# Gradient loop with tokens turned early and 64-column gradient products; first stage's products as pairs on quarters

### What does this kernel compute?

```python
xc = patches @ W.T + b                                  # tokens, 64 features
x = (xc - mean) / sqrt(var + eps)                       # layer norm over features
keys, values = x @ Wk, x @ Wv
alr = sigmoid(x @ Wlr + blr) * MAX_ALR                  # a learning rate per token
a1 = keys + silu(keys @ Ws[0] + bs[0])
preds = a1 + silu(a1 @ Ws[1] + bs[1])
loss = sum(mean((preds - values) ** 2, -1) * alr)
gWs, gbs = grad(loss)(Ws, bs)
nWs = p * (1 - LR * WD) - LR * g / (sqrt(g * g) + EPS)  # for each p, g of weights and biases
```

### What does the change do?

- First stage: the two products of a group are each made of two 64x64 matmuls, `other_half` for the centring and `same_half` for the variances; `w_tok` is no longer block diagonal.
- Loop, TensorE: the tokens of group g are turned before layer 2's products, not after; layer 2's gradient is turned after them; layer 1's gradient, then the silu, is turned ahead of `gradient`, which is now last.
- `gradient` has 64 columns in each matmul, 48 of them for a group of 512 in place of 32 with 128. The product of silu and layer 1's gradient, which nothing used, is left out. Of layer 1's, even and odd tiles gather in two quarters, and a 128-row `wk_twice` adds them.
- VectorE: the error comes before layer 1's weighted rows, and the next group's `slope1` after `add_gradient`. ScalarE: the token rows come before layer 2's curves.
- Of the eleven high and low parts, three stay in the loop; eight follow it.

```diff
@@ -204,7 +204,7 @@
         gsum = sb("gsum", [128, 2 * D])
         gparts = sb("gparts", [128, 2, 2 * D])
-        wk_less0 = sb("wk_less0", [128, 2 * D])
+        wk_less0, wk_twice = [sb(n, [128, 2 * D]) for n in ("wk_less0", "wk_twice")]
         own = sb("own", [128, OWN * TOK])
...
@@ -235,8 +235,7 @@
         wide = lambda name: first(name, [128, WIDE])
         fraw = first("fraw", [128, F_ALL])
-        w_tok = first("w_tok", [128, 128])[:]
-        w_z1, w_kw1, w_kmv, w_w1t, w_turn = [first(n, [128, D])[:] for n in ("w_z1", "w_kw1", "w_kmv", "w_w1t", "w_turn")]
+        w_tok, w_z1, w_kw1, w_kmv, w_w1t, w_turn = [first(n, [128, D])[:] for n in ("w_tok", "w_z1", "w_kw1", "w_kmv", "w_w1t", "w_turn")]
         w_w1 = fraw[:, F_W1:F_W1 + D]
         halves = [slice(a, a + D) for a in (0, D)]
...
@@ -518,6 +517,8 @@
...
             SPLIT.append((mraw[:, part], wmh[:, part], wml[:, part], 1))
+        SPLIT_EARLY = 3
         FIRST_LOADS = ((fraw[:], A["fw"]), (con[:, 0:C_FIRST], A["con"][:, 0:C_FIRST]), (ws[:], A["ws"]))
...
@@ -552,7 +553,7 @@
             setting = Steps(pool, S["pool_set"])
-            first_settings = [(w_tok, 0.0), (eps_ln[:], EPS_LN),
+            first_settings = [ (eps_ln[:], EPS_LN),
                               (own[D:, :], 1.0)]
             settings = [(wz_pair[:], 0.0), (w1_pair[:], 0.0), (xs_rows[0][:, :, 0:1], 1.0), (xs_rows[1][:, :, 0:1], 1.0), (wt[:], 0.0)]
...
@@ -686,8 +687,9 @@
...
                 last = mm(P[:, 5, l * D:(l + 1) * D], fraw[0:D, F_KT:F_KT + 2 * D], ws[0:D, l, 0:D], start=True, stop=True)
             last.then_inc(S["fold_w_ps"], 1)
-            mm(P[0:D, 6, 0:D], con[0:D, C_LESS0:C_LESS0 + D], fraw[0:D, F_KV:F_KV + D],
-               start=True, stop=True).then_inc(S["less0_ps"], 1)
+            for r in halves:
+                last = mm(P[r, 6, 0:D], con[0:D, C_LESS0:C_LESS0 + D], fraw[0:D, F_KV:F_KV + D], start=True, stop=True)
+            last.then_inc(S["less0_ps"], 1)
             def tiled(b, lhs, rhs, ready):
@@ -704,9 +706,17 @@
...
                 tiled(OWN_BANK[i], lambda t: own[:, i * TOK + t * TP:i * TOK + (t + 1) * TP], tokw[:], S["own_ps"])
-            def product(bank, weights, moving, g, first=True, last=True):
-                return mm(P[:, bank, 0:GROUP_W[g]], weights, moving, start=first, stop=last)
+            def same_half(bank, weights, moving, g, first, last):
+                for r in halves:
+                    ins = mm(P[r, bank, 0:GROUP_W[g]], weights(r), moving[r, :], start=first, stop=last)
+                return ins
+            def other_half(bank, weights, moving, g, first, last):
+                for k, r in enumerate(halves):
+                    ins = mm(P[halves[1 - k], bank, 0:GROUP_W[g]], weights[r, :], moving[r, :], start=first, stop=last)
+                return ins
             def centred(g):
@@ -716,7 +726,7 @@
                 if g >= 4:
                     pe.wait_ge(S["x1f_ready"], g - 3)
-                product(g % 4, w_tok, x1f[:, cols_of(g)], g).then_inc(S["hc_ps"], 1)
+                other_half(g % 4, w_tok, x1f[:, cols_of(g)], g, True, True).then_inc(S["hc_ps"], 1)
             def variances(g):
@@ -727,7 +737,8 @@
...
                 if g >= 4:
                     pe.wait_ge(S["log_ready"], g - 3)
-                product(4 + g % 4, con[:, C_MEAN:C_MEAN + 128], hsq[g % 2][:, 0:GROUP_W[g]], g).then_inc(S["var_ps"], 1)
+                same_half(4 + g % 4, lambda r: con[r, C_MEAN + r.start:C_MEAN + r.stop], hsq[g % 2][:, 0:GROUP_W[g]], g, True,
+                          True).then_inc(S["var_ps"], 1)
...
@@ -741,18 +752,6 @@
...
                     own_tokens(g - OWN_FROM)
-            def same_half(bank, weights, moving, g, first, last):
-                for r in halves:
-                    ins = mm(P[r, bank, 0:GROUP_W[g]], weights(r), moving[r, :], start=first, stop=last)
-                return ins
-            def other_half(bank, weights, moving, g, first, last):
-                for k, r in enumerate(halves):
-                    ins = mm(P[halves[1 - k], bank, 0:GROUP_W[g]], weights[r, :], moving[r, :], start=first, stop=last)
-                return ins
             def to_rows(src, g, banks, at, weights, turned_back):
...
@@ -766,14 +765,25 @@
...
+                n = 2 * GROUP_W[g] // CHUNK
+                xs = xs_rows[g % 2]
+                def add(t, out, rows, cols, layer, first, last):
+                    for k, r in enumerate(halves):
+                        ins = mm(P[out, B_DZ + 1 - k, GRAD_AT + cols.start:GRAD_AT + cols.stop], xs[r, t, rows],
+                                 dz_rows[r, t, layer], start=first, stop=last)
+                    return ins
+                low, high = halves
+                pe.wait_ge(S["xs_saved"], 2 * g + 2)
                 pe.wait_ge(S["dz_saved"], 2 * g + 2)
-                pe.wait_ge(S["xs_saved"], 2 * g + 2)
-                n = 2 * GROUP_W[g] // CHUNK
                 for t in range(n):
-                    for c in halves:
-                        for k, r in enumerate(halves):
-                            last = mm(P[c, B_DZ + 1 - k, GRAD_AT:GRAD_AT + 2 * D], xs_rows[g % 2][r, t, c],
-                                      dz_rows[r, t, :], start=t == 0, stop=t == n - 1)
+                    add(t, low, low, high, high, t == 0, t + 1 == n)
+                    add(t, high, high, high, high, t == 0, t + 1 == n)
+                for t in range(0, n, 2):
+                    add(t, low, low, low, low, t == 0, t + 2 == n)
+                    last = add(t + 1, high, low, low, low, t == 0, t + 2 == n)
                 last.then_inc(S["grad_ps"], 1)
...
@@ -805,64 +815,65 @@
...
                     same_half(B_DA, lambda r: w_w1t[r, :], dz2f[:, 0:GROUP_W[g - 1]], g - 1, True,
                               True).then_inc(S["da_ps"], 1)
+                if g < GROUPS:
+                    if g >= 1:
+                        pe.wait_ge(S["xs_saved"], 2 * g)
+                    else:
+                        pe.wait_ge(S["x1f_ready"], GROUPS)
+                    to_rows(x, g, (B_XS, B_XS + 1), 0, lambda r: w_turn[r, :], "xs_turned")
+                if g < GROUPS:
+                    if g >= 1:
+                        pe.wait_ge(S["kmv_used"], g)
+                    pe.wait_ge(S["curve1"], 3 * g + 1)
+                    other_half(B_KMV, w_kmv, x, g, True, False).then_inc(S["early_ps"], 1)
+                    pe.wait_ge(S["early_ps"], 2 * g + 1)
+                    same_half(B_Z2, lambda r: w_w1[r, :], s1, g, False, True).then_inc(S["z2_ps"], 1)
+                if g >= 1:
                     if g >= 2:
                         pe.wait_ge(S["grad_added"], g - 1)
                     to_rows(dz2f, g - 1, (B_DZ + 1, B_DZ), 0, own_half, "dz_turned")
+                if g == 0:
+                    pe.wait_ge(S["own_ready"], OWN)
+                    transposes(lambda t: x1_pair[:, t, :, :].rearrange("p i f -> p (i f)"), 128, XT_BANK, S["xt_ps"])
+                if g + 1 < GROUPS:
+                    pe.wait_ge(S["curve1"], 3 * g + 2)
+                    other_half(B_Z1, w_z1, x1f[:, cols_of(g + 1)], g + 1, True, True).then_inc(S["z1_ps"], 1)
                 if g < GROUPS:
-                    if g == 0:
-                        pe.wait_ge(S["x1f_ready"], GROUPS)
-                    else:
-                        pe.wait_ge(S["kmv_used"], g)
-                    pe.wait_ge(S["curve1"], 3 * g + 1)
-                    other_half(B_KMV, w_kmv, x, g, True, False).then_inc(S["early_ps"], 1)
-                    pe.wait_ge(S["early_ps"], 2 * g + 1)
-                    same_half(B_Z2, lambda r: w_w1[r, :], s1, g, False, True).then_inc(S["z2_ps"], 1)
-                    if g >= 1:
-                        pe.wait_ge(S["xs_saved"], 2 * g)
-                    to_rows(x, g, (B_XS, B_XS + 1), 0, lambda r: w_turn[r, :], "xs_turned")
+                    pe.wait_ge(S["early_ps"], 2 * g + 2)
+                    same_half(B_KMV, own_half, s1, g, False, True).then_inc(S["kmv_ps"], 1)
                 if g >= 1:
...
                     pe.wait_ge(S["dz_saved"], 2 * g - 1)
                     to_rows(dz1f, g - 1, (B_DZ + 1, B_DZ), 0, own_half, "dz_turned")
-                if g == 0:
-                    pe.wait_ge(S["own_ready"], OWN)
-                    transposes(lambda t: x1_pair[:, t, :, :].rearrange("p i f -> p (i f)"), 128, XT_BANK, S["xt_ps"])
-                if g + 1 < GROUPS:
-                    pe.wait_ge(S["curve1"], 3 * g + 2)
-                    other_half(B_Z1, w_z1, x1f[:, cols_of(g + 1)], g + 1, True, True).then_inc(S["z1_ps"], 1)
                 if g < GROUPS:
-                    pe.wait_ge(S["early_ps"], 2 * g + 2)
-                    same_half(B_KMV, own_half, s1, g, False, True).then_inc(S["kmv_ps"], 1)
+                    pe.wait_ge(S["xs_saved"], 2 * g + 1)
+                    to_rows(si1[g % 2], g, (B_XS + 1, B_XS), GRAD_AT, own_half, "xs_turned")
                 if g >= 1:
                     gradient(g - 1)
```

(91 more changed lines are left out.)

### Where does the old version spend its time?

One profiled execution on the slowest core, in us unless ns is written; L12 is line 12 of the kernel. 1 busy time (PEld: TensorE's weight loads), 2 busy tenths in 40 slices (PEclk: granted clock), 3 DMA queues, 4 the chain that ended last, 5 costly groups with the idle time before them and its releaser, 6 DMA issues.

```text
span 352.9 us, 8807 instructions; the slowest of 8 cores (349.7 to 352.9 us)
## 1 busy us (share of the span) xinstructions
PE 300.7 (85%) x3736; PEld 190.5 (54%) x3736; DVE 222.1 (63%) x470; ACT 184.4 (52%) x354; POOL 44.0 (12%) x67
## 2 busy tenths in 40 slices
PE   2999679999999976836699789979887998999996
PEld 2364246766666665415584456645445464665563
DVE  2246757878888884476979636762554867654452
ACT  1599858766777560132390234457666464444441
POOL 8001100000000000002500001120430221111211
PEclk9999989999999997585879757998989998999999
DMA  6997000000000000000000000000000000000000
GB/s 152 315 246 157 3 3 4 4 4 4 4 6 5 5 2 4 0 0 0 1 2 0 0 0 2 0 2 0 4 1 0 2 0 0 2 21 3 2 13 10
DMA packets 4454, 8.64 MB, mean 24 GB/s; under 512 B 2528, under 2 KB 3232, under 8 KB 4288
## 3 DMA queue, kind: packets, MB, share of 16 engines
q1 hardware_dynamic: 4416, 8.09, 9.3%
HBM read 7.68 MB, written 0.40 MB: 23 GB/s over the span
## 4 chain that ended last, share of the span: by engine, by line
PE 63%; DVE 21%; ACT 7%; issue 4%; DMA 2%; POOL 1%; SPq 0%; DVEq 0%; ACTq 0%
PE P L1102 10%; PE P L775 7%; PE P L753 5%; DVE mx L1685 5%; PE P L762 5%; PE P L709 4%; PE P L1004 4%; PE P L1127 4%; PE P L1124 3%; PE P L961 3%; PE P L1017 3%; PE P L747 3%; DVE dz_rows L1525 3%; DVE dsum L1488 2%; DMA x1f<-in_patches 2%
## 5 line engine op out<-in xcount | busy, mean ns | idle before, releaser
L1393 ACT ACTIVATE su<-P 128x448 f32<-128x448 f32 (+3 forms) x48 | 23.8, 498 | 37.0 <-PE P L1102 34.7
L1685 DVE TENSOR_REDUCE mx<-P 112x1 f32<-112x336 f32 (+5 forms) x80 | 34.0, 478 | 12.8 <-PE P L964 9.4
L1102 PE MATMUL P<-xm,wmh 128*128 128x448 f32 (+3 forms) x96 | 36.0, 377 | 3.6 <-ACT su L1393 1.7
L1340 ACT ACTIVATE pt<-P 112x672 f32<-112x672 f32 (+3 forms) x44 | 26.2, 643 | 23.0 <-PE P L1004 22.8
L1797 DVE TENSOR_TENSOR hh<-su,P 128x448 f32<-128x448 f32 (+3 forms) x48 | 26.3, 560 | 11.5 <-ACT su L1393 9.9
L1102 PE MATMUL P<-xm,wml 128*128 128x448 f32 (+3 forms) x96 | 33.0, 346 | 0.0
L961 PE MATMUL P<-kx,qx 128*112 128x336 f32 (+4 forms) x80 | 29.4, 416 | 2.0 <-DVE mx L1685 1.6
L1180 ACT ACTIVATE si<-P,fraw 128x512 f32<-128x512 f32 (+1 forms) x26 | 17.4, 670 | 22.1 <-PE P L747 22.1
L775 PEld LDWEIGHTS P<-dz_rows,xs_rows 64*64 64x64 f32 x784 | 22.4, 138 | 10.4 <-DVE dz_rows L1525 10.4
L1102 PEld LDWEIGHTS P<-xm,wmh 128*128 128x128 f32 (+1 forms) x96 | 17.9, 187 | 16.3 <-issue 9.8
L775 PE MATMUL P<-dz_rows,xs_rows 64*64 64x128 f32 x784 | 25.7, 282 | 1.0 <-DVE dz_rows L1525 1.0
(11 more groups left out here) (237 smaller groups left out, 661.6 us busy)
## 6 DMA issues: line engine op xcount, KB each, us to landing
x1f<-in_patches SPq DMA_DIRECT2D x2, 768.0 KB, 11.5
mraw<-in_w SPq DMA_DIRECT2D x2, 724.0 KB, 17.6
x1f<-in_patches SPq DMA_DIRECT2D x1, 832.0 KB, 13.6
con<-in_con SPq DMA_DIRECT2D x1, 823.0 KB, 15.6
rope<-in_rope SPq DMA_DIRECT2D x1, 588.0 KB, 16.5
x1f<-in_patches SPq DMA_DIRECT2D x1, 512.0 KB, 7.9
own<-in_own SPq DMA_DIRECT2D x1, 392.0 KB, 9.8
w<-in_w SPq DMA_DIRECT2D x1, 384.0 KB, 18.8
```

The source lines that it names most:

```text
L1102: last = mm(P[0:m, b + n % 2, 0:width(c)], w[:, o:o + m], xm[j][:, tok_cols(c)], start=(w is wmh), stop=(w is wml))
L1340: nc.scalar.activation(pt[0:TP, kb % 2, 2 * hp:2 * hp + 2, q0:q1], P[0:TP, b:b + 2, unread:unread + q1 - q0], ACT.Exp, scale=float(HD) ** ...
L1393: nc.scalar.activation(su[0:r, n % 2, 0:w], P[0:r, 2 + n % 2, 0:w], ACT.Silu).then_inc(S["silu_done"], 1)
L1685: V.reduce_max(part, flat[0:TP, o:o + k1 - k0], axis=AX.X).then_inc(S["smax_read"], 1)
```

### What were the times without the change?

| | |
|---|---|
| time, median of 3 runs (lowest, highest) | 355.79 us (353.63, 356.45) |
| profiled execution: its time, and its span on the slowest core | 354.72 us, 352.9 us |
| TensorE matmul / VectorE / ScalarE busy, share of the span | 85% / 63% / 52% |
| in the loop, 90 to 110 us: matmul / VectorE / ScalarE busy | 18.55 / 16.98 / 13.83 us of 20 |
| granted clock in the loop, 90 to 110 us | 1.00 of 2.4 GHz |
| granted clock after it, 130 to 150 us, and 150 to 170 us | 0.67, 0.73 |
| chain that ended last, by engine | PE 63%, DVE 21%, ACT 7%, issue 4%, DMA 2% |
| its largest lines within the loop | L775 (gradient) 7%, L753 5%, L762 (turning) 5% |

### What was expected?

The prediction took TensorE to bound the loop and, after the change, ScalarE the first stage. Its terms, -7.5 + 0.5 + 0.6 - 1.3 = -7.7 us, led to 348.0 us, range 344.0 to 353.0.

### Did it help?

The edit cost 1.0% of the run time.

| | changed kernel | kernel before, same runs |
|---|---|---|
| time, median of 15 runs (lowest, highest) | 358.0 us (355.72, 360.34) | 354.01 us (352.53, 356.47) |
| ratio, 95% interval | 1.010 (1.0073 to 1.0127) | |

The change makes the kernel 1% slower. 348.0 us was predicted. All ratios in this document, and the medians given for the experiments, leave out executions in which the cores of one die ran longer at a lower granted clock.

A forecast was written before the change was run, and what follows sets the result against it.

The forecast's parts named there:

- TensorE sets the pace of the loop: Loop: TensorE bounds each group at 7.18 us, idle only 0.54 us before layer 1's gradient is turned.
- the 48 gradient products of 64 columns: Loop, layer 1's gradient products: 1.38 us a group instead of 1.92, so 0.54 us less.
- the idle time would go and most of it come back ahead of the gradient products: Loop, TensorE: 0.54 us idle before layer 1's turning goes; most returns as a wait before the gradient products.
- The 6.55 us for a group: Loop: estimated time of a group after the change, 0.63 us less than 7.18.
- taking 0.63 us off each of 12 groups: Loop: each group 0.63 us shorter, over 12 groups 7.5 us won.
- The 1.3 us to be won in the first stage: First stage: paired products halve TensorE's time, ScalarE then sets the pace; 1.3 us won over the stage.
- One low part was to cost 0.6 us: After the loop: one part now stands between the last gradient and its addition, costing 0.6 us.
- the other seven fall into waits: After the loop: the other seven moved parts fall into waits of the optimiser step and the recall.
- The 0.5 us for the three parts that stay in the loop: Loop: three parts staying in early groups give 0.5 us back.
- The rival named in the prediction, the clock: Loop: TensorE's granted clock falls; half speed for a quarter costs some 18 us, giving 366 us; slower by over 1%: 0.04.

### Why was the prediction wrong?

The main cause of the measured outcome: TensorE runs out of instructions in the loop. The change makes it use 500 instructions for a group of 512 columns, where it used 436, and the 192 of the gradient products in 1.63 us where 128 took 1.92. Instructions arrive in transfers of 16 KB, one for 256 of them, each of 0.9 to 1.5 us, and the next block starts no sooner than 1.18 us after its transfer ended. Before, in 68 us of the loop, TensorE never used up a block in less than 3.47 us and never stood at a boundary; after, it does so in down to 2.48 us and stands there for 0.97 us (median) 58 times in 141, or about 7 us a core in those 68 us. Eleven groups took 84.5 us for 79.0. The pauses within them add up to 8.0 us a core (median); without them some 76.5 us are left, less than before. On the two cores that the half clock (0.5 of 2.4 GHz) spared, 75.0 us are left, which is eleven times the 6.8 us of a group without a pause. The decisive runs: with the gradient products of before and all else changed, the kernel took 352.9 us, 0.7% faster than before (ratio 0.9928); with the new products alone in the old kernel it took 359.75 to 365.0 us, 1.9% slower; and with 128 instructions put ahead of an unchanged loop, the pauses stayed at the same count of instructions and fell on other operations.

The Trainium skill, page "Runtime: NRT & Kernel Launch", section "Instruction fetch mechanics", says that an engine's instructions are refilled in blocks of 16 KiB, or 256 instructions, fetched while the current block runs, and that this is mostly hidden. The block size agrees with the trace. That it is hidden holds for the kernel before (no pause at 128 boundaries), not for this one (58 at 141); the measurement decides. The page "Advanced Engine Details and Errata", section "ISA Cache", says "Only 2 cache lines!"; no run here measured how many blocks TensorE holds. The traces show that in the changed kernel each of those 58 pauses ended only after a transfer that had begun 0.8 to 1.7 us into the block before it.

Point by point:

- That TensorE sets the pace of the loop, idle only for 0.54 us ahead of layer 1's turning, was right for the kernel before.
- That the 48 gradient products of 64 columns would take 3 x 0.46 = 1.38 us, 0.54 less, was too good: they took 1.63 us, 0.29 less. The rate of the turns, 0.029 us for a product, didn't carry over; it was 0.034.
- That the idle time would go and most of it come back ahead of the gradient products was right: it stands there with 0.43 us. The 6.55 us for a group would have been too low even so: groups without a pause take 6.8. Over eleven groups that mis-sized term is 2.8 us.
- The step that failed was taking 0.63 us off each of 12 groups, as if only TensorE's work and its waits for other engines counted. With the pauses, 8.0 us of them in eleven groups, most groups take 7.5 to 8 us. Summed over eleven groups, 5.5 us were lost where 6.9 (11 x 0.63) were to be won. The count of instructions wasn't in the sum at all.
- The 1.3 us to be won in the first stage were low, with the right cause: the tokens are done 2.0 us sooner, ScalarE at 9.45 us busy of 10 sets the pace, and with the single products put back they come 2.1 us later.
- One low part was to cost 0.6 us ahead of the last addition: the gradient sums come 0.4 us later after the last dz1f (3.1 us for 2.7). That the other seven fall into waits was nearly right: the recall ends 0.2 us later after the updated weights. The 0.5 us for the three parts that stay in the loop was not measured by itself.
- The rival named in the prediction, the clock, isn't the main cause. It does cost something: on six of the eight cores the half clock reached into the loop's first group, which took 9.0 to 9.8 us there and 8.2 on the two others, where the kernel before has 7.2. Over eleven groups it cost about 1.5 us (76.5 us without the pauses, for 75.0 on the two spared cores). But with the first stage's single products back, which took the half clock out of most of that group, the kernel took 366.83 us.

What stays open: how soon after a boundary the next transfer begins varies, and why was not found. The medians over the cores' boundaries are 0.5 us in the kernel before and 1.1 to 1.2 us in the kernels with many pauses, and single transfers began up to 3.0 us after the boundary. With such a late one, even blocks that took 3.4 to 3.6 us were followed by a pause (110 of 227 in eight kernels), which is as slow as the quickest blocks of the kernel before. So the cost of a given placing of the code can't yet be forecast: the same loop took 84.5, 88.4 and 89.6 us for eleven groups behind three lengths of code, and with 36 gradient products a group in place of 48 (452 instructions in place of 500) four or five of eleven groups were still lengthened by pauses, and the kernel took 354.8 us.

### What carries over to other kernels?

Count TensorE's instructions as well as its columns: a float32 product stands as two weight loads and two matmuls, so cutting products into narrower ones buys time in the array with instructions. In these eight kernels a pause followed nearly every block of 256 that was used up in under 3.0 us (97 of 110), not quite half of those in 3.0 to 3.6 us (203 of 454), and none that took longer (0 of 510). In a trace, look for idle time of TensorE put down to "issue" in the middle of a run of like products, and count the loads between two such places. When a loop's steps are uneven and repeat with a drift, compare the length of its code with 256 and 512 instructions before looking for a wait.

### What was not expected of the hardware?

- TensorE can be held up by its own instruction supply in a loop without branches: in the changed kernel 0.7 to 1.5 us at a time, mostly each 512 instructions; the boundaries halfway between fell where TensorE used its instructions more slowly or stood waiting in any case.
- Instructions far from the loop change its time: 128 of them, some 30 us ahead of most of the groups that then took longer, made eleven groups 3.9 us slower (88.4 for 84.5), with 2.8 us more of pauses in them.
- The average rate doesn't tell. 500 instructions a group with 7.3 us for each gave one pause in 144 boundaries, where the extra ones stood in an idle moment; 500 in the same order, with the extra ones in the gradient products, gave 69 in 139.
